# The last eight strips of a final 1x1 layer as three products of 16 bit halves

### What does this kernel compute?

```python
# layer 0: groupnorm, 1x1 to 256 channels, a 3x3 depthwise conv with predicted taps, mish, 1x1 back to 128
x = x + _L0_conv_ref(_gn(x), ...)
# layer 1: per pixel, over the 128 channels; all of it is linear up to the relu
def _L1_conv_ref(x, freq_mask, amp_w, amp_b, phase_w, phase_b):
    xf = fftshift(fft(x, axis=1), axes=1) * freq_mask
    amp = einsum('bchw,oc->bohw', xf.real, amp_w) + amp_b
    ph = einsum('bchw,oc->bohw', xf.imag, phase_w) + phase_b
    return relu(real(ifft(ifftshift(complex(amp, ph), axes=1), axis=1)))
x = x + _L1_conv_ref(_gn(x), ...)       # _gn: mean and variance over whole groups of an image
```

### Which lines change?

Of the 16 final strips the last eight (s from 8 to 15) are split into a high half (the strip cast to f16) and a low half (strip minus high half, in f16), as is the matrix. TensorE then makes three f16 matmuls for each 512 columns in place of one float32 matmul. VectorE casts: three strips behind `last_residual` and ahead of the norm's `variance`, the other five one by one ahead of the first five final adds; the matrix is split right behind the fold. GpSimd subtracts: two strips ahead of its last left-over add, six behind it. The halves lie in buffers that are free by then.

```diff
+        SPLIT = 8
+        def split_x1(s):
+            if s < SPLIT + 3:
+                both = w2p[:, (s - SPLIT + 1) // 2, (s - SPLIT + 1) % 2, :, :].rearrange("p t o -> p (t o)")
+                return both[:, 0:SP], both[:, SP:2 * SP]
+            if s == SPLIT + 3:
+                return wa0[:, 0, 0:SP], wa0[:, 1, 0:SP]
+            j = s - SPLIT - 4
+            return tuple(ring[:, 8 * j:8 * j + 8, :].rearrange("p r c -> p (r c)") for ring in (hi, lo))
+        l1_high, l1_low = wb[:, 0, 0, 0:C], wb[:, 0, 1, 0:C]
 ...
         # tensor
                 pair = final_pair(s)
+                if s >= SPLIT:
+                    if s == SPLIT:
+                        eng.wait_ge(l1_low_ready, 1)
+                    eng.wait_ge(x1_low_ready, s - SPLIT + 1)
+                    xh1, xl1 = split_x1(s)
+                    for t in range(2):
+                        o, part = pair[:, t * TP:(t + 1) * TP], slice(t * TP, (t + 1) * TP)
+                        mm(o, l1_high, xh1[:, part], start=True, stop=False)
+                        mm(o, l1_high, xl1[:, part], start=False, stop=False)
+                        mm(o, l1_low, xh1[:, part], start=False, stop=True).then_inc(layer1_mm, 1)
+                    continue
 ...
         # vector
             for t in range(2):
                 last_residual(t)
+            def x1_high(s):
+                if s == SPLIT:
+                    eng.wait_ge(x1_ready, 2 * (N - 1))
+                    eng.wait_ge(conv_done, N)
+                    eng.wait_ge(hidden_mm, 4 * N)
+                if s == STRIPS - 1:
+                    eng.wait_ge(last_ready, 2)
+                V.tensor_copy(split_x1(s)[0], strip(N - STRIPS + s)).then_inc(x1_high_ready, 1)
+            for s in range(SPLIT, SPLIT + 3):
+                x1_high(s)
             variance("1", B - 1)
 ...
             scaled_means("1", B - 1)
+            eng.wait_ge(layer1_folded, B)
+            V.tensor_copy(l1_high, lpt[:]).then_inc(l1_high_ready, 1)
+            eng.wait_ge(l1_high_ready, 1)
+            V.tensor_tensor(l1_low, lpt[:], l1_high, ALU.subtract).then_inc(l1_low_ready, 1)
             for s in range(STRIPS):
+                if s < STRIPS - SPLIT - 3:
+                    x1_high(SPLIT + 3 + s)
 ...
         # gpsimd
+            def x1_low(s):
+                high, low = split_x1(s)
+                eng.wait_ge(x1_high_ready, s - SPLIT + 1)
+                P.tensor_tensor(low, strip(N - STRIPS + s), high, ALU.subtract).then_inc(x1_low_ready, 1)
 ...
             for q, (m, t) in enumerate(LEFT):
                 if q == 5:
+                    for s in range(SPLIT, SPLIT + 2):
+                        x1_low(s)
                     eng.wait_ge(layer1_folded, B)
                 add(m, t, left_z(q))
+            for s in range(SPLIT + 2, STRIPS):
+                x1_low(s)
```

More of the change, by code:

```diff
@@ L210, in conv_preact_kernel @@
         dft_copied = sem("dft_copied")
+        l1_high_ready = sem("l1_high_ready")
+        l1_low_ready = sem("l1_low_ready")
+        x1_high_ready = sem("x1_high_ready")
+        x1_low_ready = sem("x1_low_ready")
         final_added = sem("final_added")
```

### Where does the old version spend its time?

How to read it: one execution, slowest core, us unless ns; L and a number is a source line. 1 busy time by engine, 2 the same in 40 slices (tenths; PEclk the granted TensorE clock), 3 DMA queues, 4 the chain that set the end, 5 groups by cost and what they waited for, 6 DMA issues and landing times.

```text
span 600.2 us, 6547 instructions; the slowest of 8 cores (587.0 to 600.2 us)
## 1 busy us (share of the span) xinstructions
PE 498.5 (83%) x2008; PEld 224.4 (37%) x2008; DVE 502.9 (84%) x574; ACT 419.1 (70%) x736; POOL 311.8 (52%) x224
## 2 busy tenths in 40 slices
PE   0119789698699998897999977999999999997796
PEld 0106333343244343442444433444444444433342
DVE  2763899999999998854889989799999999997364
ACT  0337888888888987564777874778777877748454
POOL 0611325556455665644676734667666777655300
PEclk9999899999898887777888987999999999999887
DMA  8980432322344311100111111144443333011366
GB/s 223 331 296 4 136 90 52 88 53 55 87 125 121 87 19 18 18 12 8 17 19 18 18 19 18 35 98 98 99 113 88 88 87 90 35 54 51 153 267 245
DMA packets 16818, 53.01 MB, mean 88 GB/s; under 512 B 2064, under 2 KB 2064, under 8 KB 16784
## 3 DMA queue, kind: packets, MB, share of 16 engines
q1 hardware_dynamic: 12240, 44.31, 22.2%
q0 software_dynamic: 4032, 7.34, 8.9%
q10 hardware_dynamic: 512, 0.96, 0.5%
HBM read 43.16 MB, written 16.78 MB: 100 GB/s over the span
## 4 chain that ended last, share of the span: by engine, by line
PE 36%; DVE 25%; ACT 15%; issue 14%; DMA 4%; POOL 3%; SPq 2%; DVEq 0%; ACTq 0%; POOLq 0%
DVE psY L1060 16%; PE psA L791 13%; PE psOL L840 9%; DVE psS L1075 7%; DMA X<-in_x_dram 4%; ACT xh L442 2%; SPq L328 2%; ACT ob L520 2%; PE psY L979 2%; PE psB L979 2%; PE psOL L979 2%; POOL zl L1266 2%; ACT zl L467 1%; ACT X L505 1%; ACT wm L495 1%
## 5 line engine op out<-in xcount | busy, mean ns | idle before, releaser
L1060 DVE SCALAR_TENSOR_TENSOR psY<-xh,vectors,psY 128x1024 f32<-128x1024 f32 x184 | 236.1, 1283 | 1.2
L1075 DVE SCALAR_TENSOR_TENSOR psS<-side,vectors,psS 128x512 f32<-128x512 f32 x256 | 192.2, 751 | 2.6
L1258 POOL TENSOR_TENSOR X<-X,ob 128x512 f32<-128x512 f32 x62 | 80.5, 1299 | 180.1 <-ACT ob L520 180.1
L840 PE MATMUL psOL<-wm,packed 128*128 128x512 f32 x252 | 133.1, 655 | 8.2 <-issue 7.4
L791 PE MATMUL psA<-hi,wa 128*128 128x512 f16 (+5 forms) x324 | 101.1, 387 | 2.8 <-POOL wa L1227 2.8
L791 PE MATMUL psA<-hi,w2p 128*128 128x512 f16 (+5 forms) x324 | 97.0, 368 | 0.0
L1266 POOL TENSOR_TENSOR zl<-zl 128x1024 f32<-128x1024 f32 x40 | 94.7, 2367 | 2.9 <-ACT zl L467 1.0
L467 ACT ACTIVATE zl<-xh,vectors 128x1024 f32<-128x1024 f32 x72 | 78.2, 1141 | 10.2 <-DVE psY L1060 10.0
L1060 DVE SCALAR_TENSOR_TENSOR psY<-xh,vectors,zl 128x1024 f32<-128x1024 f32 x32 | 44.2, 1382 | 36.2 <-ACT wm L495 36.2
L840 PEld LDWEIGHTS psOL<-wm,packed 128*128 128x128 f32 x252 | 51.0, 211 | 58.8 <-issue 52.9
L1253 POOL TENSOR_TENSOR lo<-X,hi 128x1024 f16<-128x1024 f32 x32 | 70.2, 2197 | 3.1 <-ACT hi L557 3.1
(11 more groups left out here) (199 smaller groups left out, 682.4 us busy)
## 6 DMA issues: line engine op xcount, KB each, us to landing
X<-in_x_dram SPq DMA_DIRECT2D x48, 512.0 KB, 5.5
out_dram<-X SPq DMA_DIRECT2D x31, 512.0 KB, 2.7
hi<-in_x_dram POOLq DMA_DIRECT2D x28, 256.0 KB, 4.3
X<-in_w_t_dram SPq DMA_DIRECT2D x2, 640.0 KB, 20.1
X<-in_w_t_dram SPq DMA_DIRECT2D x2, 512.0 KB, 20.7
packed<-in_weights_dram ACTq DMA_DIRECT2D x1, 640.0 KB, 12.1
out_dram<-X SPq DMA_DIRECT2D x2, 256.0 KB, 2.9
wm<-in_dft_dram ACTq DMA_DIRECT2D x1, 256.0 KB, 6.5
```

What stands on the lines that cost most here:

```text
L840: last = mm(out_bank(n, t), woutt[:, h, :], wm[:, n % 2, h, t * TP:(t + 1) * TP], start=(h == 0), stop=(h == 1))
L1060: V.scalar_tensor_tensor(out=rows_of(tap_y), in0=xh[:, 8 * j + dy:8 * j + dy + 8, dx:dx + W], scalar=kk[i % 2][:, TAPS + k:TAPS + k + 1], ...
L1075: V.scalar_tensor_tensor(out=side_y, in0=side[:, 8 * j + dy:8 * j + dy + 8, dx:dx + SIDE], scalar=kk[i % 2][:, k:k + 1], in1=side_y, op0=A ...
L1258: P.tensor_tensor(half(n, t), half(n, t), ob[:, t, :], ALU.add).then_inc(x1_ready, 1)
```

### How fast was the old version?

| what | value |
|---|---|
| profiled execution (slowest core), its span | 600.2 us |
| spans of the eight cores | 587.0 to 600.2 us |
| lowest, median, highest of three runs | 600.55, 622.15, 624.07 us |
| busy in the span: PE, DVE, ACT, POOL | 83%, 84%, 70%, 52% |
| granted TensorE clock 540 to 561 us, 561 to 593 us | 1.00, 0.81 |
| PE busy, 571 to 593 us | 22.0 of 22 us |
| DMA 571 to 582 us: share, rate | 0.62, 254 GB/s |
| a subtraction of 128x1024 to f16 on POOL (L1253) | 2197 ns |
| last add of a left-over strip on POOL (L1271) starts | 560.75 us |
| first matmul of the 16 strips starts | 560.93 us |

### What was predicted before the run?

The prediction took TensorE to set the pace where the change acts, in the final strips. From 622.15 us it took 4.0 for the f16 products and added 0.8 for casts: 619.0 us, range 594 to 623.

### Faster or slower?

Slower: a run takes 1.4% more time than it did.

The kernel became slower: the ratio of after to before is 1.014, with a 95% interval of 1.011 to 1.018. The medians of five runs each are 608.78 us after and 601.57 us before. (The median of 622.15 us ahead of the prediction came from three runs of which two were disturbed; the ratio leaves such runs out.) The forecast was 0.5% faster.

The account below looks back on a forecast made before the run.

Parts of the forecast that it names:

- Saving of 4.0 us from the f16 products: Last eight strips on TensorE: 16.8 us of float32 matmuls become 12.8 us at clock 0.81, saving 4.0 us.
- 0.8 us for the three casts ahead of the variance: Norm's chain on VectorE: three casts mostly fit into idle time if each takes half of 1.22 us; 0.8 us added.
- 2.06 us of idle time: VectorE ahead of the variance, idle from 556.78 to 558.84 us before the change; three casts were to go there.
- At worst VectorE falls behind by some 0.7 us for each of four strips, and it catches up: Other five casts, beside the first strips: lag is less than four buffers of relus absorb, recovered at the 2.10 us pitch.
- GpSimd's subtractions end near 577.5 us, well before they are needed: Eight GpSimd subtractions at 2.2 us each end near 577.5 us, well before the strips that need them.
- The way to a slower kernel that the forecast named: VectorE and GpSimd slow each other, subtractions take 4.4 us, end 3.6 us later, 625.8 us; slower by over 2%: 0.03.
- 7.2 us behind the last matmuls: End of kernel in the slower case: 7.2 us follow the last strip's matmuls, which take 1.6 us.

### Why was the prediction wrong?

**The main cause** of the 1.4% is GpSimd's eight subtractions, which run beside a VectorE on which the end now depends. In these traces a VectorE operation with both inputs in SBUF, or a cast of a strip, does not run at the same time as a GpSimd operation that reads SBUF; the later one waits until the other has ended. It costs time in two places: in the norm's chain (tiny operations, from the last residual to the folded matrix), and in the adds and casts of the final strips. With the casts left out and the subtractions kept, the kernel was still 1.7% slower (1.0% to 2.4%); with the subtractions left out and the casts kept it was 0.6% faster (0.1% to 1.1%); with neither casts nor subtractions, but with GpSimd filling the same buffers for 2.9 us a strip without reading, it was 0.2% faster, with no final add over 1.23 us. The Trainium skill, page "SBUF — State Buffer", section "Who interferes with whom", says so: a VectorE instruction with two SBUF inputs contends with a GpSimd instruction that reads SBUF, "not with one that only writes it". These traces agree: the same 128x1 operation took 1.88 us beside a subtraction and 0.22 us beside a fill.

**Saving of 4.0 us from the f16 products: right at the clock it named.** The forecast was that eight strips go from 2.10 to 1.6 us each at a clock that stays at 0.81. The changed kernel starts its f16 matmuls 0.26 us apart, 1.57 us a strip, at 0.81. From first to last matmul it took 30.7 us in place of 34.4. With the casts and subtractions left out the tail was about 4 us shorter at granted clocks of 0.81 to 0.83, but 1 us shorter where the clock was 0.90 to 0.94, and the ratio of the whole time was 0.996 (0.990 to 1.002). So the 4.0 us hold at the clock that the forecast named and not above it.

**0.8 us for the three casts ahead of the variance: the size failed.** The forecast knew casts of 0.6 to 1.2 us and asked if they fit into 2.06 us of idle time. A cast alone takes 0.68 us, so three would have fitted. They began, however, under GpSimd's left-over adds and went on into its first subtraction: 5.3 us for the three, and then the 128x1 operation behind them took 2.07 us in place of 0.22, under the second subtraction. The norm's chain became 5.1 us longer, not 0.8. With the subtractions left out it was 1.3 us longer, so some 3.8 us of it are the subtractions'.

**"At worst VectorE falls behind by some 0.7 us for each of four strips, and it catches up": this step failed most.** It took VectorE's durations of a trace in which GpSimd was idle in the final loop. In the changed kernel a strip's add and cast took 3.67 us, 1.1 for the add and 2.5 for the cast in which it waits for a subtraction, against 2.10 us at most for TensorE's strip: 1.6 us or more behind on each, not 0.7. It did not catch up before TensorE had finished: the last add ended 3.7 us after the last matmul and not 1.6. By then the adds came back to back, a strip every 1.14 us. That is faster than the strips of 512 KB were stored: on the slowest core their stores landed about 1.5 us apart, and the time from issue to landing grew from 2.6 to 7.0 us (2.6 to 3.1 us before). The end came 7.6 us after the last add where it had come 3.6 us after it. Added up over the tail: 5.1 for the chain, less 3.7 for the products, 2.1 for the late adds and 4.0 for the stores behind them are 7.5 us, and the measured tail grew by 7.4. The terms are measured parts of the tail; that each would come back by itself is not shown.

**"GpSimd's subtractions end near 577.5 us, well before they are needed": right in its conclusion, beside the point.** They took 3.04 us each in the loop and the last ended at 586.3 us; no strip of TensorE waited for one. The price was not their lateness but what VectorE did meanwhile. With the first two moved behind the norm's chain, the chain was 3.8 us shorter and the tail as long as before that move (51.0 against 51.1 us): they then met the adds and casts of the final strips.

**The way to a slower kernel that the forecast named** had the two engines slowing each other, but priced it through TensorE waiting for late subtractions and gave it 0.03. The engine pair was right, the path (through VectorE to the buffers and the stores) was not. Its sum also put 7.2 us behind the last matmuls; in the trace of before their modelled end is at 595.1 us and the span ends at 600.2, 5.1 us later, which makes 1.5 us later in place of 3.6.

In the stretch of the change the trace of before shows no VectorE operation held up, since GpSimd does little there. In the main loop both engines are busy, and VectorE's commonest operation, a tap of the convolution, is not held up either. It reads one input from PSUM, and 184 of them took 1272 to 1291 ns, most beside a busy GpSimd. By the same section of "SBUF — State Buffer" in the Trainium skill, a VectorE instruction with at most one SBUF input, outside the two-port modes, does not contend; the trace agrees. But the same line has 32 taps that read both inputs from SBUF, and of these three took 2.1 to 2.4 us, each beside a GpSimd operation. The source view of before:

```profile
L1060 DVE SCALAR_TENSOR_TENSOR psY<-xh,vectors,psY x184: 1272/1283/1291, 60.9 to 545.6; 128x1024 f32<-128x1024 f32 x184
L1060 DVE SCALAR_TENSOR_TENSOR psY<-xh,vectors,zl x32: 1281/1292/2387, 59.6 to 534.2; 128x1024 f32<-128x1024 f32 x32
```

The norm's operations showed the price too, and the forecast didn't look there. The variance operation (line 1007 of before) runs four times, and the timeline of before has one of them inside the main loop, ending with a GpSimd operation:

```profile
347.23 2.37 POOL L1266 TENSOR_TENSOR zl<-zl 128x1024 f32<-128x1024 f32 x1
...
347.74 1.87 DVE L1007 SCALAR_TENSOR_TENSOR vectors<-vectors 128x1 f32<-128x1 f32 x1
```

It took 1.87 us there and 0.22 us in the norm's chain at the end of the kernel.

What stays open: how much of the loss and of the products' small gain is due to the stores. Without casts and subtractions the f16 strips followed each other every 1.57 us at a granted clock of 0.81, and the end came 3.4 to 3.5 us after the last add; on the cores with a clock of 0.90 to 0.93 most followed every 1.30 us, and it came 4.8 to 5.7 us after it. That fits stores that drain a strip about every 1.5 us, but no run changed the stores by themselves.

### What carries over to other kernels?

Before giving GpSimd work beside a stretch that VectorE or a chain of tiny operations sets, look at where both engines' operands lie, not only at who is idle. In these traces a VectorE operation with both inputs in SBUF and a GpSimd operation that reads SBUF ran in turns, and a 0.2 us link of a chain then took up to 2 us. When a cost is moved off a chain, check that the receiving stretch isn't one that sets the end as well. And an engine that falls behind in a loop that ends in stores pays twice: once when it ends late, and again when its bunched stores have to drain.

### What did the runs show of the hardware?

The wait is what is left of the GpSimd operation, however small the waiting one is: two operations on 128x1 elements took 1.39 to 2.07 us beside a subtraction, and 0.16 and 0.22 us without one. When both engines have work queued they take turns: adds of 1.2 us and subtractions of 2.1 us came to one pair every 3.1 us. A float32 to f16 cast of 128x1024 on VectorE took 0.68 us alone, against 1.22 us for a two-input operation with the same output size in the kernel before. A cast waits for a GpSimd fill as well: the 128x128 cast took 0.85 us beside a fill and 0.22 us in the kernel with neither casts nor subtractions of strips, while the two-input operations of the same trace were not held up. That fits the section "Who interferes with whom" of the page "SBUF — State Buffer" in the Trainium skill, by which casts can enter a two-port mode, and a VectorE instruction in such a mode contends with GpSimd. No view names the mode of a cast.
